# A two-layer metaformer with routing, local attention and a graph: where twelve dense half-steps and the first edge keys stand

### What does this kernel compute?

```python
# layer 0, feed-forward (t: 4096 x 256; top_i, top_w: one pair for the whole image)
h = gelu(t @ W1[e] + b1[e]); y = h @ W2[e] + b2[e]; out = sum of top_w * y; t = t + layer_norm(out + x)
# layer 1, feed-forward
h = (x @ W_gat).reshape(M, 4, 4)
e = leaky_relu(a_src[src] + a_dst[dst])
e_max = segment_max(e, dst)
alpha = exp(e - e_max[dst]) / segment_sum(exp(e - e_max[dst]), dst)
agg = segment_sum(h[src] * alpha, dst) + b_gat        # then layer norm, top 2 of 4, softmax: g
for ei in range(4):
    hh = gelu(x @ W1[ei] + b1[ei]); out += g[ei] * (hh @ W2[ei] + b2[ei])
```

### What was edited?

In the experts' stage the first edge piece is loaded ahead of the weights, and DVE makes the first keys ahead of the weighting of the output weights. TensorE begins on the arrival of the weights, and waits for the weighting in front of the first output product. In the edge maxima's stage a place of weight 16 is put in front of the four turns' places, so 16/64 of the 48 half-steps, twelve, run ahead of the first spread; the other 36 are shared among the turns' places in the same proportions.

```diff
@@ expert_stage, sync
+            load_edges(0, 0)
             for j in range(2):
                 e = sp.value_load(top_i[0:1, j:j + 1], min_val=0, max_val=7)
 ...
-            for b in range(2):
-                load_edges(b, b)
+            load_edges(1, 1)
@@ expert_stage, tensor
             hist.open(nc, pe)
-            pe.wait_ge(weighted, 6)
+            pe.wait_ge(loaded, 16 * 8 + 1)
 ...
                         if q == 2:
+                            pe.wait_ge(weighted, 6)
                             pe.wait_ge(z_done, n + 1)
                         if q >= 2:
                             out(q - 2)
@@ expert_stage, vector (add_output and rows are only moved up)
             hist.constants(dve)
+            keys(0, 0, 0)
             dve.wait_ge(loaded, 16 * 8 + 1)
 ...
             dve.wait_ge(weighted, 6)
-            keys(0, 0, 0)
             rows(0, 0)
@@ edge_max_stage
     PLACES = (1, 0, 1, 0, 1, 4) + (1, 0, 0, 1, 0, 0, 1, 0) + (1, 1)
+    SURE_PLACES = (16,) + 2 * SURE * PLACES
@@ edge_max_stage, tensor
+            products(sure, None, 0, SURE_PLACES)
             for c in range(TURN):
                 dst_row(0, 0, c)
             for c in range(2):
                 a_rows(0, 0, c)
 ...
             for n in range(2 * SURE):
-                edges(n, n % 2, sure, None, len(PLACES) * n, 2 * SURE * PLACES)
+                edges(n, n % 2, sure, None, 1 + len(PLACES) * n, SURE_PLACES)
@@ edge_max_stage, scalar
+            for k in sure.share(0, SURE_PLACES):
+                sure.answer(act, k)
             for g in range(2):
                 copy_rows(0, 0, g)
             for n in range(2 * SURE):
-                edges(n, n % 2, sure, None, len(PLACES) * n, 2 * SURE * PLACES)
+                edges(n, n % 2, sure, None, 1 + len(PLACES) * n, SURE_PLACES)
```

More of the change, by code:

```diff
@@ L1284, in _ @@
             hist.constants(dve)
[L1285 to L1291, removed]
             def add_output(n, b):
@@ L1305, in _ @@
             keys(0, 0, 0)
+            dve.wait_ge(loaded, 16 * 8 + 1)
+            for j in range(2):
+                dve.tensor_scalar(w2[:, j], w2[:, j], top_w[:, j:j + 1], None, ALU.mult).then_inc(weighted, 1)
+                dve.tensor_scalar(b2w[:, j], b2[:, j], top_w[:, j:j + 1], None, ALU.mult).then_inc(weighted, 1)
+            dve.wait_ge(weighted, 5)
+            dve.tensor_tensor(b2s[:], b2w[:, 0], b2w[:, 1], ALU.add).then_inc(weighted, 1)
+            dve.wait_ge(weighted, 6)
             rows(0, 0)
@@ L1884, in a_rows, with products @@
                 mm.then_inc(a_ready, 1)
+            def products(run, i, at, places):
+                for k in run.share(at, places):
+                    run.product(pe, k, i)
+            products(sure, None, 0, SURE_PLACES)
             for c in range(TURN):
@@ L1889, in _ @@
                 a_rows(0, 0, c)
-            def products(run, i, at, places):
-                for k in run.share(at, places):
-                    run.product(pe, k, i)
             def edges(n, b, run, i, at, places):
```

### Where does the old version spend its time?

The page is one execution under the profiler, slowest core; times in us unless marked ns, Lnnn a source line. Parts: engine busy times, 40 slices in busy tenths (PEclk is TensorE's granted clock), DMA queues, the critical chain, the costliest instruction groups (busy, mean ns, idle before and its releaser), DMA issues. The chain is left out here.

```text
span 2757.3 us, 38775 instructions
## 1 busy us (share of the span) xinstructions
PE 2503.9 (91%) x14444; PEld 1215.9 (44%) x14444; DVE 1849.6 (67%) x3073; ACT 1388.6 (50%) x1575; POOL 260.6 (9%) x248
## 2 busy tenths in 40 slices
PE   7996999999999999999885999788884997999998
PEld 4771222222222222222252555364553775666666
DVE  2554888888888888888647999464653664434663
ACT  1335999999999999999501111103311121223211
POOL 2220000000000000000020000032024112522000
PEclk8998999999999999999997999898987999999999
DMA  2213000000110000000103110000021000000000
GB/s 67 69 46 100 9 9 8 9 9 9 34 45 9 9 9 9 9 9 1 62 0 108 46 46 15 1 1 1 1 70 10 2 2 5 3 2 3 8 23 31
DMA packets 55105, 62.40 MB, mean 23 GB/s; under 512 B 19234, under 2 KB 45090, under 8 KB 54434
## 3 DMA queue, kind: packets, MB, share of 16 engines
q1 hardware_dynamic: 50594, 59.23, 6.8%
q0 software_dynamic: 4352, 1.06, 0.8%
HBM read 42.99 MB, written 17.27 MB: 22 GB/s over the span
## 5 line engine op out<-in xcount | busy, mean ns | idle before, releaser
L645 ACT ACTIVATE program_residual<-attention_s_ps,attention_neg_bound 128x1024 f32<-128x1024 f32 x684 | 712.2, 1116 | 37.7 <-PE attention_s_ps L563 20.6
L563 PE MATMUL attention_s_ps<-attention_q_stack,k_stacks 128*128 128x512 f16 x2048 | 521.3, 383 | 32.0 <-DMA attention_q_stack<-qk_scratch 23.6
L563 PEld LDWEIGHTS attention_s_ps<-attention_q_stack,k_stacks 128*128 128x128 f16 x2048 | 158.6, 98 | 514.6 <-ACT program_residual L645 242.5
L645 ACT ACTIVATE attention_probs<-attention_s_ps,attention_neg_bound 128x1024 f32<-128x1024 f32 x340 | 356.6, 1115 | 18.4 <-PE attention_s_ps L563 9.7
L575 PE MATMUL attention_o_ps<-program_residual,v_all 128*32 128x512 f32 x2736 | 329.0, 598 | 0.0
L669 DVE TENSOR_TENSOR attention_quad_sums<-attention_half_sums 128x1024 f32<-128x1024 f32 x256 | 313.6, 1225 | 8.8
L662 DVE TENSOR_TENSOR attention_half_sums<-program_residual 128x1024 f32<-128x1024 f32 x172 | 204.5, 1220 | 50.4 <-ACT program_residual L645 50.4
L662 DVE TENSOR_TENSOR attention_half_sums<-attention_probs,program_residual 128x1024 f32<-128x1024 f32 x172 | 204.5, 1219 | 42.8 <-ACT program_residual L645 42.8
L662 DVE TENSOR_TENSOR attention_half_sums<-program_residual,attention_probs 128x1024 f32<-128x1024 f32 x168 | 199.7, 1219 | 42.1 <-ACT attention_probs L645 42.1
L575 PE MATMUL attention_o_ps<-attention_probs,v_all 128*32 128x512 f32 x1360 | 163.5, 598 | 0.0
L2581 PE MATMUL dense_hidden_ps<-graph_normed,experts_w_sb 128*128 128x512 f32 x320 | 152.5, 602 | 10.1 <-ACT dense_hidden L2607 8.8
(11 more groups left out here) (447 smaller groups left out, 3232.2 us busy)
## 6 DMA issues: line engine op xcount, KB each, us to landing
k_stacks<-qk_scratch SPq DMA_DIRECT2D x64, 128.0 KB, 3.0
attention_q_stack<-qk_scratch SPq DMA_DIRECT2D x64, 128.0 KB, 3.1
expert_raw<-in_edges SPq DMA_DIRECT2D x16, 512.0 KB, 4.9
qkv_x_in<-in_x SPq DMA_DIRECT2D x8, 512.0 KB, 3.9
qk_scratch<-qkv_k_parts SPq DMA_DIRECT2D x32, 128.0 KB, 2.0
program_residual<-in_x SPq DMA_DIRECT2D x1, 4096.0 KB, 13.3
keys_scratch<-expert_key_chunk SPq DMA_DIRECT2D x8, 512.0 KB, 3.0
experts_w_sb<-in_ew SPq DMA_DIRECT2D x2, 2048.0 KB
```

The costliest lines, as they stand in the source:

```text
L563: mm = nc.tensor.matmul(s_ps[:, n % AHEAD, i], kst[:, j, t * P:(t + 1) * P], qst[:, G % 2, j], start=True, stop=True)
L645: nc.scalar.activation(slot(n), s_ps[:, n % AHEAD], ACT.Exp, bias=nbias[:, h:h + 1], scale=1.0 / (QS * KS)).then_inc(exp_done, 1)
```

### How long did it take before?

| what | us |
|---|---|
| time, median of 3 (lowest, highest) | 2764.61 (2755.9, 2774.12) |
| the profiled execution's own time | 2759.16 |
| its span | 2757.3 |
| PE busy (share of the span) | 2503.9 (91%) |
| DVE busy | 1849.6 (67%) |
| ACT busy | 1388.6 (50%) |
| edge loads (expert_raw<-in_edges, 16 of 512 KB), median from issue to landing | 4.9 |

### Did it help?

Run time stayed within half a per cent, down by 0.43%.

| | before | with the change |
|---|---|---|
| time, median of 20 runs (us) | 2765.06 (2755.90 to 2778.56) | 2752.91 (2744.89 to 2767.35) |
| ratio, with its 95% interval | | 0.9957 (0.9942 to 0.9972) |
| the profiled execution's own time, and its span | 2759.16, 2757.3 | 2744.89, 2743.2 |

The account below looks back on a forecast made before the run. The prediction took TensorE as the bound in both stages: 17 us from the edge maxima plus 6.5 us from the routed experts, 23.5 us (0.85%), giving 2741 us, 8 in 10 between 2728 and 2755.

Parts of the forecast that it names:

- The step that failed: Edge maxima's turns: twelve half-steps at 1.73 us of TensorE leave, up to 20.8 us, with about 2 us kept by gaps.
- The late first rows: Edge maxima's opening: twelve half-steps take about 23.5 us, end 5.3 us late, and about 3.5 us comes back.
- Sum for this stage: Edge maxima: 20.8 - 1.8 - 2 = 17 us net gain.
- The routed experts' stage: Keys start near 1460.7 instead of 1469.0, one-hot rows come 6 us earlier, stage ends about 6.5 us earlier.
- The further half microsecond: Routed experts: a short low-clock stretch saved, beyond one-hot rows 6 us earlier, for about 6.5 us.
- The forecast other side: Edge turns set by DVE's chain; only late first row products (5 us) and slower weight landing remain, about 2770 us.

### Why the prediction had the direction right and the size too large

**Main cause.** The kernel got 12 us faster because TensorE does twelve dense half-steps in a stretch in which it was idle, at the opening of the edge maxima's stage. With this part alone the kernel measured 14.8 us and, a second time, 15.2 us less (9 to 21 and 8 to 20 us by the intervals), and the stage was 13.0 to 13.2 us shorter in four profiles. The earlier first keys take 4.2 to 5.3 us off their own stage, where 6.5 us were forecast; alone they measured 1.6 us, in an interval of 6 us less to 4 us more.

**The step that failed.** The sum took twelve half-steps at TensorE's full price, 1.73 us each or 20.8 us, and let only 2 us of that be lost to gaps. The four turns gave 15.3 us: 3.1 us in the first, and 4.1 us in each of the other three, so 1.27 us for a half-step. TensorE was busy nearly all of a turn, but it was not the bound all through. A turn is a chain of DVE and TensorE, in which DVE works 20.7 us whatever is put between, and a half-step is worth only what it makes DVE wait. In the first turn DVE made its eight masks without a wait in both kernels (14.2 us), so nothing came off there. In the others the masks fell from 17.7 to 16.9 us, the wait in front of the first merge by 2.0 us, and the merges by 1.2 us, for three half-steps of 1.73 us; TensorE began to wait for masks. The forecast had read one wait of the turn, 3.53 us ahead of the first merge, and it was the longest by far. DVE's waits behind the other half-steps were 0.84 to 0.88 us in the masks and 1.35 to 1.89 us at the merges, since DVE has work of its own to do beside a half-step (1.8 us for a column of masks). With three half-steps fewer still, the turn fell from 29.2 to 26.1 us, 1.04 us each. With none, it was 27.1 us and not shorter, at a granted clock of 0.75 instead of 1.00; put back to the high clock it would be about 23.6 us by an estimate from the steps of these turns, so some 0.4 us for each of the last six. That the value of a half-step falls is shown; how much of it each wait takes is read from the timelines and was not isolated.

**The late first rows.** Forecast: TensorE starts at the low clock, ends about 5.3 us after the columns are ready (its own terms, 23.5 us against 18.35 us from the opening, give 5.2), and gets 3.5 us of it back. Measured: the destination rows were 5.1 us later against the stage's opening, and DVE's first mask 2.4 us later, so 2.7 us came back. The first three half-steps took 8.12 us, the granted clock being 0.52 in their first 5.7 us and 1.00 from there on. The step holds, 0.6 us too kind. The Trainium skill, "TensorE: Matmul & The Clock Gate", section "What's actually happening", says that the array runs at 1.2 GHz after idling until activity releases it to 2.4 GHz. By that rule a block put into an idle stretch runs at the low clock at first, and the trace agrees (8.12 us, where three half-steps take 5.2 us at the high clock).

**Sum for this stage.** 15.3 less 2.4 is 12.9, about the 13.0 us by which the stage got shorter, against 17 forecast. The kernel's time lies inside the range that was given, 2728 to 2755 us, but the range was wide: the gain is about half of the forecast one.

**The routed experts' stage.** Forecast 6.5 us, measured 5.3 us in the change's profile, and 4.3 and 4.6 us with the part in others. The mechanism is the forecast one: keys began before the weights had landed, and TensorE's wait for the weighting lay within the old wait for one-hot rows. The edges' first load was issued 1.3 us after the stage opened, so keys began 0.9 us later than the estimate of 5.4 us after the opening, and the one-hot rows came 5.3 us earlier instead of 6. The further half microsecond, forecast from a shorter stretch at the low clock, did not come. TensorE, having waited 4.50 us for the weighting, ran the next output product at a granted clock of 0.51 (3.65 us instead of 1.88), and came to the first count 1.2 us after the rows were ready. In the two profiles with a saving of 4.3 and 4.6 us it came 2.2 and 2.1 us after them, so part of the saving goes there; that this is the cause was not isolated.

**Behind both stages.** The stage of the gates, which nobody edited, took 71.3 us in the two profiles without the edge part and 72.8 to 73.0 us in the six with it. In the change's trace the granted clock dips there. The columns are stretch, length, busy time of PE, PEld, DVE, ACT and POOL, the granted clock, DMA share and GB/s; the first fence is before, the second after:

```profile
2540.00:2560.00 20.00, 13.96 (x48) 8.64 (x47) 14.29 (x49) 8.69 (x11) 0.00 (x0) 1.00 0.00 0
```

```profile
2525.00:2545.00 20.00, 13.96 (x44) 8.99 (x44) 12.80 (x46) 7.98 (x10) 0.00 (x0) 0.91 0.00 0
```

One output product bears it: behind a wait of 2.79 us it took 3.52 us, where before the change it took 1.99 us behind the same wait (2.80 us). So about 1.5 us is given back, which the forecast did not have. What sets this dip was not tested. With it the stages add up to 16.8 us (13.0 + 5.3 - 1.5).

**What stays open.** The first comparison gave 12 us (8 to 16), the second of the same kernel 21 us (14 to 28). The stages' 16.8 us lie just outside the first and inside the second. So this study does not say how the missing 5 us of the first comparison came about, beyond that unchanged layer norms differ by 6 us from one profile to another. That the first comparison has the whole change at less than its larger part alone (12 against 14.8 us) is within the intervals, and nothing is to be read from it.

**The forecast other side.** It was named that DVE's chain, and not TensorE, would set the turns and leave only the delay. It bounds them in part, and took 5.5 us of the 20.8 us; it did not take all.

### What carries over to other kernels?

An engine that is busy for 97% of a loop's turn (32.31 of 33.3 us) can still be worth less than its own time: price each piece that is taken out of the turn by the wait of the other engine behind it, not by the busy engine's duration. Here a half-step of 1.73 us was worth about 0.9 us between masks, 1.4 us between merges, and more only where several stood ahead of one wait of 3.5 us. Fill an idle stretch up to where it ends, and count the low clock at its start. A change that gives 5 us in 2,750 is read from its stage in the trace, since whole runs of one kernel spread over more than 20 us.

### What did the runs show of the hardware that was not expected?

The granted clock fell inside a loop as soon as its filler was gone. With nine and with six half-steps per turn it was 1.00; with none, 0.75, in a turn in which TensorE was busy 19.4 of 27.1 us. It was 0.98 to 1.00 in most of the masks and 0.50 in the merges, in each of three turns running. Before the merges TensorE had waited 4.27 us; in them it was busy 9.4 of 9.8 us, and the clock stayed low. A step of the merges went from 0.93 to 1.24 us. So dense filler shortened the steps around it: six half-steps made the turn 1 us shorter than none. The Trainium skill, "TensorE: Matmul & The Clock Gate", section "HAM oscillation — how this bites in real kernels", describes a loop whose waits let the clock fall again in every round; this run agrees, with DVE's masks in place of the loads described there. Also, the same two layer norms took 94.9 us in one profile and 106.5 us in another, at granted clocks of 0.83 and 0.92 against 0.74 and 0.78.
